# A two-layer vision tower on eight cores: masked products on VectorE, halved image loads, other banks in the last stage

### Which function is being tuned?

```python
def reference(x, ...):
    h = gelu(patches(x, width=25, stride=12) @ tok_weight + tok_bias)   # exact GELU, 82 tokens x 64
    # layer 0: attention with relu scores, divided by the row's count, causal
    n = layernorm(h)
    q, k, v = n @ Wq.T, n @ Wk.T, n @ Wv.T
    a = relu(where(causal, q @ k.T, 0)) / max(row, 1)
    h = h + (a @ v) @ Wo.T
    # layer 0: 6 experts of three layers (relu), best 2 by a router with a hidden layer
    n = layernorm(h)
    h = h + sum_over_top2(weight_e * (relu(relu(n @ w1[e] + b1[e]) @ w2[e] + b2[e]) @ w3[e] + b3[e]))
    # layer 1: causal softmax attention from compressed q and kv, 16 of 64 columns rotated (rope)
    n = layernorm(h)
    cq, ckv = n @ Wq_comp, n @ Wkv_comp
    q = concat(cq @ Wqc, rope(cq @ Wqr));  k = concat(ckv @ Wkc, rope(ckv @ Wkr));  v = ckv @ Wv
    h = h + softmax(causal(q @ k.T / sqrt(64))) @ v
    # layer 1: 8 experts of two layers (gelu), best 2, with a skip of their own
    n = layernorm(h)
    return h + n + sum_over_top2(weight_e * (gelu(n @ w1[e] + b1[e]) @ w2[e] + b2[e]))
```

### What does the change do?

Five things are done together. The spread of queries (layer 0) and keys (layer 1) is one product on VectorE with a mask of ones and zeros (`halves`, for keys with the score's scale in it), which writes the zeros as well; ScalarE's two half copies for each tile go, and so do the memsets of the eight tiles. The loads of images 1 to 3 are cut in two halves each, with a semaphore for either half, and the identity and the first bias come in a small load of their own ahead of them. In the second expert stage the banks of the attention, which has ended by then, take the transposed routing weights (quarters 1 to 3) and the sums of the odd quarters. The last quarter of that stage forms its sum with tokens on partitions, so that no copy and no turn follow it. The programs of all four engines are ordered anew; among this, the filler between the taps of image 0 waits for other memsets and is halved, and taps of images 1 and 2 stand where filler stood before.

```diff
+TOKEN_MAJOR = ((1, 3),)
...
+        "halves": np.kron(np.eye(2), np.ones((D, 1)))[:, [0, 1, 0, 1]].astype(np.float32) * np.array([1.0, 1.0, SCALE, SCALE], np.float32),
...
 
-PACK_EARLY = [("ident", (128,)), ("tok_bias", (1,)), ("ra_raw", (4, D)), ("relu_mask", (L,))]
+PACK_FIRST = [("ident", (128,)), ("tok_bias", (1,))]
+PACK_EARLY = [("ra_raw", (4, D)), ("halves", (4,)), ("relu_mask", (L,))]
...
+        def combine_bank(i, c):
+
+            return sa_front if i and c else o_bank
+
+        def sum_bank(i, c):
+
+            return sa_back if i and c % 2 else o_bank
+
+        def turned_sum(i, c):
+
+            return sum_bank(i, c)[0:L, 256:512]
+
+        def token_major(i, c):
+
+            return (i, c) in TOKEN_MAJOR
         sa_front, sa_back = bank(6), bank(7)
         sa_out = bank(7)[0:L, 0:Q * (D + 1)].rearrange("p (b d) -> p b d", d=D + 1)
...
+                def load_image(c, half):
+                    columns = slice(half * TAPS // 2, (half + 1) * TAPS // 2)
+                    sp.dma_start(image[c - 1][:, columns], A["image"][c - 1][:, columns]).then_inc(image_loaded[c][half], 16)
...
                     sp.dma_start(head[half][:], A[f"head{half}"]).then_inc(head_loaded[half], 16)
+                sp.dma_start(first[:], A["first"]).then_inc(first_loaded, 16)
+                load_image(1, 0)
                 sp.dma_start(early[:], A["early"]).then_inc(early_loaded, 16)
-                load_image(1)
-                load_image(2)
-                load_image(3)
+                load_image(1, 1)
+                for c in (2, 3):
+                    load_image(c, 0)
+                    load_image(c, 1)
                 load_moe(0)
                 sp.dma_start(late[:], A["late"]).then_inc(late_loaded, 16)
...
-                    for t in (*q0, *k1, *cp[0], *cp[1]):
+                    for t in (*cp[0], *cp[1]):
                         pool.memset(t[:], 0.0).then_inc(tiles_cleared, 1)
...
 
                 preps = [prepare(0), prepare(1)]
-                clear_weights()
                 clear_blank()
                 clear_tiles()
-                round_constants()
+                clear_weights()
                 root(0, 0)
                 root(0, 1)
+                round_constants()
+                go(preps[0], 3)
                 root(1, 0)
                 go(preps[0], 3)
+                root(0, 2)
+                go(preps[0], 3)
+                go(preps[1], 1)
                 round_causal()
-                go(preps[0], 5)
-                root(0, 2)
-                go(preps[0], 1)
+                go(preps[1], 1)
                 root(1, 1)
                 root(0, 3)
                 root(1, 2)
                 root(1, 3)
                 root(2, 0)
                 root(2, 1)
+                go(preps[1], 2)
                 root(3, 0)
                 root(2, 2)
...
-                def copy_apart(dst, src):
-                    for s in (0, 1):
-                        rows = slice(s * D, (s + 1) * D)
-                        ins = act.activation(dst[rows, :, s, :], src[rows].rearrange("p (j l) -> p j l", l=L), ACT.Copy)
-                    return ins
-
-                def ra_copy_q(c):
-                    act.wait_ge(tiles_cleared, N_TILES)
-                    act.wait_ge(ra_q_done, c + 1)
-                    copy_apart(q0[c], ra_xqo[:, 0:QCOLS]).then_inc(ra_q_ready, 1)
...
                 def copy_combine(i, c):
                     act.wait_ge(ct_turned[i], c + 1)
-                    act.activation(ct[i][c][:], o_bank[:, 0:QCOLS // 2].bitcast(BF16).rearrange("p (b l) -> p b l", l=L), ACT.Copy).then_inc(ct_ready[i], 1)
+                    act.activation(ct[i][c][:], combine_bank(i, c)[:, 0:QCOLS // 2].bitcast(BF16).rearrange("p (b l) -> p b l", l=L), ACT.Copy).then_inc(ct_ready[i], 1)
 
                 def copy_sum(i, c):
                     act.wait_ge(o_done[i], c + 1)
-                    act.activation(summed_out[c][:], o_bank[:, 0:QCOLS], ACT.Copy).then_inc(o_copied[i], 1)
+                    act.activation(summed_out[c][:], sum_bank(i, c)[:, 0:QCOLS], ACT.Copy).then_inc(o_copied[i], 1)
...
-                def copy_qk(c):
-
+                def copy_q(c):
                     act.wait_ge(qk_done, c + 1)
-                    act.activation(q1[c][:], sa_front[:, 0:QCOLS], ACT.Copy)
-                    for s in (0, 1):
-                        rows = slice(s * D, (s + 1) * D)
-                        ins = act.activation(k1[c][rows, :, s, :], sa_front[rows, QCOLS:2 * QCOLS].rearrange("p (j l) -> p j l", l=L), ACT.Copy, scale=SCALE)
-                    ins.then_inc(qk_ready, 1)
+                    act.activation(q1[c][:], sa_front[:, 0:QCOLS], ACT.Copy).then_inc(q_copied, 1)
 
...
-                        pe.wait_ge(image_loaded[c] if c else head_loaded[0], 16)
+                        pe.wait_ge(image_loaded[c][0] if c else head_loaded[0], 16)
                     if first == 0:
 
                         if c >= 2:
                             pe.wait_ge(stored, c - 1 if c == 2 else c)
                     for t in range(first, end):
-                        if c == 0 and t == HALF_TAPS:
-                            pe.wait_ge(head_loaded[1], 16)
+                        if t == HALF_TAPS:
+                            pe.wait_ge(image_loaded[c][1] if c else head_loaded[1], 16)
                         i, m = TAP[t]
                         for s in (0, 1):
                             mm = pe.matmul(conv_bank[c][s * D:(s + 1) * D, 0:QCOLS], tap_weights(t), tap_image(c, i)[:, :, s, m:m + L],
...
+                    if i == 0 or c == 0:
+                        wait(pe, added[2 * i + 1], c)
+                    elif c == 1:
+                        pe.wait_ge(sa_v_ready, NQ)
+                    else:
+                        pe.wait_ge(ct_ready[1], c)
                     for j in range(QPAIR):
-                        mm = pe.transpose(o_bank[:, j * L // 2:(j + 1) * L // 2].bitcast(BF16), cp[i][c][:, 2 * j:2 * j + 2, :].rearrange("p b c -> p (b c)"), ident16[0:L, 0:L])
+                        mm = pe.transpose(combine_bank(i, c)[:, j * L // 2:(j + 1) * L // 2].bitcast(BF16), cp[i][c][:, 2 * j:2 * j + 2, :].rearrange("p b c -> p (b c)"), ident16[0:L, 0:L])
                     mm.then_inc(ct_turned[i], 1)
...
                     pe.wait_ge(prepared[i], N_PREPARED[i])
+                    if i == 1 and c == 1:
+                        pe.wait_ge(added[2], NQ)
+                    elif i == 1 and c >= 2:
+                        pe.wait_ge(added[3], c - 1)
+                    bank_ = sum_bank(i, c)
                     for b in ((bo[0],) if i == 0 else (bo[1], bo_third)):
-                        pe.matmul(o_bank[:, 0:QCOLS], b[:], ct[i][c][:], start=(b is not bo_third), stop=False)
+                        if token_major(i, c):
+                            for j in range(QPAIR):
+                                pe.matmul(bank_[0:L, 128 * j:128 * j + 128], ct[i][c][:, j, :], b[:], start=(b is not bo_third and j == 0), stop=False)
+                        else:
+                            pe.matmul(bank_[:, 0:QCOLS], b[:], ct[i][c][:], start=(b is not bo_third), stop=False)
 
                 def sum_pair(i, c, k):
                     pe.wait_ge(hm_ready[i], c * NE[i] + k + 1)
-                    for s in (0, 1):
-                        mm = pe.matmul(o_bank[s * D:(s + 1) * D, 0:QCOLS], W[i]["wo"][:, k, :], last_hidden[i][c][k][:, s, :], start=False, stop=(k == NE[i] - 1))
-                    if k == NE[i] - 1:
+                    last = k == NE[i] - 1
+                    if token_major(i, c):
+                        for b in range(Q):
+                            j, s = divmod(b, 2)
+                            mm = pe.matmul(sum_bank(i, c)[0:L, D * b:D * b + D], last_hidden[i][c][k][:, s, L * j:L * j + L], W[i]["wo"][:, k, :], start=False, stop=(last and b == Q - 1))
+                    else:
+                        for s in (0, 1):
+                            mm = pe.matmul(sum_bank(i, c)[s * D:(s + 1) * D, 0:QCOLS], W[i]["wo"][:, k, :], last_hidden[i][c][k][:, s, :], start=False, stop=last)
+                    if last:
                         mm.then_inc(o_done[i], 1)
 
                 def turn_sum(i, c):
                     pe.wait_ge(o_copied[i], c + 1)
                     for j in range(QPAIR):
-                        mm = pe.transpose(o_turned[:, 128 * j:128 * j + 128], summed_out[c][:, L * j:L * j + L], ident)
+                        mm = pe.transpose(turned_sum(i, c)[:, 128 * j:128 * j + 128], summed_out[c][:, L * j:L * j + L], ident)
                     mm.then_inc(sum_turned[i], 1)
 
...
+                    pe.wait_ge(q_copied, c + 1)
+                    pe.wait_ge(k_spread, c + 1)
                     for j in range(QPAIR):
                         mm = pe.matmul(sa_front[0:L, 128 * j:128 * j + 128], xt[2][c][:, L * j:L * j + L], w_heads[:, 3, :], start=True, stop=True)
...
                 warm_up()
```

(175 more changed lines are left out.)

450 lines of the change are left out of this document (210 added, 240 removed).

### What did one profiled run look like?

How to read it: one execution, slowest core, us unless ns; L and a number is a source line. 1 busy time by engine, 2 the same in 40 slices (tenths; PEclk the granted TensorE clock), 3 DMA queues, 4 the chain that set the end, 5 groups by cost and what they waited for, 6 DMA issues and landing times.

```text
span 112.9 us, 2772 instructions; the slowest of 8 cores (109.9 to 112.9 us)
## 1 busy us (share of the span) xinstructions
PE 100.9 (89%) x936; PEld 86.0 (76%) x936; DVE 75.9 (67%) x424; ACT 57.9 (51%) x164; POOL 35.9 (32%) x77
## 2 busy tenths in 40 slices
PE   3949989999999999999999996999799998989930
PEld 3938777886798789898899895985788886858810
DVE  0000051294498999999889896599999899997610
ACT  5000141505288998486487375326858985242610
POOL 8970030037863303043021039816405005000000
PEclk9999999999999999999999999589999999999998
DMA  2989999991000000000000000000000000000100
GB/s 47 260 210 330 300 326 318 335 356 75 3 3 0 0 6 3 0 6 3 0 0 0 6 0 0 0 3 0 6 0 0 0 0 25 14 24 5 30 2 28
DMA packets 1645, 7.68 MB, mean 68 GB/s; under 512 B 152, under 2 KB 608, under 8 KB 1632
## 3 DMA queue, kind: packets, MB, share of 16 engines
q1 hardware_dynamic: 1632, 7.52, 21.5%
HBM read 7.18 MB, written 0.34 MB: 67 GB/s over the span
## 4 chain that ended last, share of the span: by engine, by line
PE 68%; DVE 11%; DMA 6%; ACT 5%; issue 3%; POOL 3%; DVEq 0%; ACTq 0%
PE bank L726 14%; PE bank L819 12%; PE bank L876 6%; DMA head<-head_dram 6%; PE bank L833 5%; PE bank L899 4%; POOL ln L384 3%; PE bank L864 3%; PE bank L767 3%; PE bank L741 2%; PE bank L774 2%; PE bank L906 2%; DVE h L1330 2%; DVE stats L1158 2%; PE bank L753 2%
## 5 line engine op out<-in xcount | busy, mean ns | idle before, releaser
L384 POOL TENSOR_TENSOR ln<-ln,power 82x4 f32<-82x4 f32 x16 | 17.5, 1095 | 52.7 <-DVE ln L1170 52.7
L819 PE MATMUL bank<-xt,moe_pack 128*128 128x164 f32 x112 | 21.3, 314 | 0.0
L1158 DVE BATCH_NORM_STATS2 stats<-h 82x6 f32<-82x64 f32 x64 | 9.6, 209 | 15.6 <-ACT h L462 15.3
L819 PEld LDWEIGHTS bank<-xt,moe_pack 128*128 128x128 f32 x112 | 16.3, 190 | 1.1 <-issue 0.5
L509 ACT ACTIVATE h<-bank,moe_pack 128x328 f32<-128x328 f32 x28 | 14.6, 529 | 4.7 <-PE bank L819 4.7
L1330 DVE TENSOR_TENSOR h<-bank,h 128x328 f32<-128x328 f32 x28 | 13.4, 493 | 1.9 <-PE bank L864 1.8
L726 PE MATMUL bank<-image,head 128*64 128x164 f32 x156 | 12.8, 307 | 0.0
L726 PEld LDWEIGHTS bank<-image,head 128*64 128x64 f32 x156 | 10.1, 136 | 1.1 <-issue 0.7
L876 PE MATMUL bank<-h,moe_pack 128*64 128x164 f32 x112 | 10.0, 312 | 0.0
L467 ACT ACTIVATE xt<-bank 128x164 f32<-128x164 f32 x16 | 4.8, 305 | 9.3 <-PE bank L741 9.2
L1178 DVE TENSOR_TENSOR xn<-xn,ln 82x256 f32<-82x256 f32 x16 | 7.2, 448 | 2.8 <-POOL ln L384 2.3
(11 more groups left out here) (156 smaller groups left out, 212.1 us busy)
## 6 DMA issues: line engine op xcount, KB each, us to landing
image<-image_dram SPq DMA_DIRECT2D x3, 1008.0 KB, 14.4
moe_pack<-moe_dram SPq DMA_DIRECT2D x1, 987.0 KB, 19.2
moe_pack<-moe_dram SPq DMA_DIRECT2D x1, 975.5 KB, 20.9
head<-head_dram SPq DMA_DIRECT2D x1, 728.0 KB, 6.8
head<-head_dram SPq DMA_DIRECT2D x1, 696.0 KB, 8.5
late<-late_dram SPq DMA_DIRECT2D x1, 370.0 KB, 19.4
out_dram<-result SPq DMA_DIRECT2D x4, 82.0 KB
early<-early_dram SPq DMA_DIRECT2D x1, 233.5 KB, 9.5
```

The lines of the kernel that those rows point to most:

```text
L384: pool.tensor_tensor(small_ln[i][c][:, 1, :], small_ln[i][c][:, 2, :], power[0:L, 0:1].broadcast_to([L, Q]), ALU.pow).then_inc(rooted[i], 1)
L819: mm = pe.matmul(both_images(hidden_bank(i, n))[:, s, :], W[i]["w1"][:, s, 2 * k:2 * k + 2, :].rearrange("p e h -> p (e h)"), xt[2 * i + 1 ...
L1158: ins = dve.bn_stats(st[:, b, :], h[c][:, b, :])
```

### What were the times without the change?

| what | value |
|---|---|
| time, median of 3 runs | 114.14 us (113.78 to 114.88) |
| time of the profiled execution | 114.9 us |
| span of its slowest core (core 1) | 112.9 us |
| spans of the cores | 109.9, 112.9, 110.0, 112.1, 110.5, 110.4, 110.8, 110.8 us |
| mean granted clock of the cores | 0.990, 0.981, 0.992, 0.982, 0.995, 0.993, 0.992, 0.996 |
| TensorE (PE) busy, slowest core | 100.9 us, 89% |
| VectorE (DVE) busy | 75.9 us, 67% |
| ScalarE (ACT) busy | 57.9 us, 51% |
| GpSimd (POOL) busy | 35.9 us, 32% |
| chain that ended last, by engine | PE 68%, DVE 11%, DMA 6%, ACT 5%, issue 3%, POOL 3% |

### What did the forecast say?

The prediction took TensorE as the bound where the change acts, VectorE close behind. From 114.1 us: front -2.3, masked products +1.0, bank -0.5, end -0.6 gave 111.7, shaded to 111.4 us; range 108.8 to 114.2.

### Did it help?

Change in run time: -3.9%.

| what | before | after |
|---|---|---|
| time, median | 114.51 us (113.78 to 115.56) | 110.66 us (109.53 to 111.85) |
| ratio, with its 95% interval | | 0.961 (0.949 to 0.973) |
| time of the profiled execution | 114.9 us | 110.04 us |
| span of its slowest core | 112.9 us (core 1) | 108.3 us (core 4) |
| spans of the cores | 109.9 to 112.9 us | 106.2 to 108.3 us |

The account below looks back on a forecast made before the run.

Parts of the forecast that it names:

- the front: Up to the first attention: half images land sooner, taps replace 0.7 us filler and 1.5 to 2 us gap; 2.3 us gained.
- the form of the last sum: At the end: the last quarter's copy and transposes, 0.32 and 0.43 us, leave the chain; 0.6 us gained.
- the masked products: In the middle: eight products of 493 ns go to VectorE, 3.9 us; 1 us charged.
- a clock loss: Slowest core, 70 to 80 us: granted clock 0.83, worth up to 1.7 us; left as is, forecast shaded 111.7 to 111.4 us.
- bank and end: Second expert stage no longer queues for one bank, about 0.5 us; last quarter's copy and transposes leave the chain, 0.6 us.
- the price of its shorter, more numerous products: At the end: smaller, more numerous products for the last sum give about 0.25 us of the gain back.
- the reason it gave for the clock: Near 70 to 80 us: clock loss left as it is, as more filler stands near there but less earlier.
- ScalarE was not the limit: In the middle: ScalarE loses sixteen short copies, but is not the limit.
- the four products for queries: In the middle: they fall early, where VectorE has room; the four for keys, 2 us, fall into its full stretch.
- The rival: Middle: key spreading keeps 3.9 us on the path, cancelling the front; second clock drop adds 1.7: 115.5 us; slower over 1%: 0.13.

### Why the forecast of faster was right, and where its sum was not

The forecast was 111.4 us from 114.1, and 110.66 us was measured (ratio 0.961, 0.949 to 0.973). The direction and the range held. That the number came so near is partly luck, as errors of the sum cancel: the front was to give 2.3 us and gave 1.0 us on the slowest cores, the form of the last sum 0.6 us and gave 0.25 us, while the masked products were charged 1 us and cost nothing. Two gains had no term: 1.4 us that the last stage won only by several parts of the change together, and a clock loss of 1.2 us that did not come, for which the forecast was shaded by 0.3 us.

**Main cause.** On the slowest cores the span fell by 4.6 us (112.9 to 108.3). Four marks on VectorE (the last add of the first attention, the last residual of the first experts, the last add of the second attention, the last result) divide it. The largest part, 2.1 us, came from the last expert stage, where further banks, new orders and routing done ahead together let TensorE work on later quarters instead of waiting. Another 1.6 us came from the stretch of the first experts, 1.2 us of which is a clock loss that did not come, and 1.0 us from the front.

**Last stage: 1.1 us predicted for bank and end, 2.1 us measured** (17.94 to 15.88 us from the last attention add to the last result, on every core). The starts of VectorE's four results, core 4 of the kernel before and then of the changed one, show the form of it:

```profile
90.57 0.42 DVE L1337 TENSOR_TENSOR result<-bank,both 82x256 f32<-82x256 f32 x1
96.11 0.42 DVE L1337 TENSOR_TENSOR result<-bank,both 82x256 f32<-82x256 f32 x1
101.24 0.42 DVE L1337 TENSOR_TENSOR result<-bank,both 82x256 f32<-82x256 f32 x1 [0.24 <-PE bank L883]
106.32 0.42 DVE L1337 TENSOR_TENSOR result<-bank,both 82x256 f32<-82x256 f32 x1 [1.41 <-PE bank L883]
```

```profile
92.82 0.41 DVE L1381 TENSOR_TENSOR result<-bank,both 82x256 f32<-82x256 f32 x1
99.97 0.41 DVE L1381 TENSOR_TENSOR result<-bank,both 82x256 f32<-82x256 f32 x1
102.20 0.42 DVE L1381 TENSOR_TENSOR result<-bank,both 82x256 f32<-82x256 f32 x1
104.09 0.42 DVE L1381 TENSOR_TENSOR result<-bank,both 82x256 f32<-82x256 f32 x1 [1.06 <-PE bank L898]
```

Before, a quarter's routing weights could not be turned until the residual of the quarter before had left the bank, and the results came 5.1 to 5.5 us apart. After, the first three come later and only the fourth earlier, the last three 1.9 to 2.2 us apart: TensorE works ahead on the first layers and the spreads of later quarters. From the last attention add to the end of the last result it is busy 16.63 of 18.37 us before and 15.74 of 16.29 us after (second number of each line, core 0 of either kernel):

```profile
87.76:106.13 18.37, 16.63 (x152) 12.92 (x148) 14.61 (x70) 8.50 (x23) 1.74 (x2) 1.00 0.05 15
```

```profile
87.97:104.26 16.29, 15.74 (x164) 13.58 (x160) 13.90 (x68) 7.85 (x21) 1.99 (x2) 1.00 0.05 15
```

Part of the drop in busy time is a first layer of 0.56 us that now runs before this stage; the stage ahead did not grow for it (12.87 and 12.91 us). What each part gives alone was tried. The banks alone, in the old kernel and order, gave 0.4 us (17.53 us), so the 0.5 us predicted for them was about right as a term by itself. The last sum with tokens on partitions gave 0.25 us and not 0.6. The prediction took 0.25 us for the price of its shorter, more numerous products, which no run shows: the last 24 of them take 1.76 us where twelve of the longer ones take 1.01 us, which eats most of the copy and the turn that they save. The other 1.4 us showed in no part alone: banks, last sum and new order put behind the old middle (the kernel before as it is up to the last softmax mix) took 18.10 us, as the routing weights of quarter 1 were ready too late and TensorE waited 1.39 us for them, with the first layer of 0.56 us still to do; from its first result on, this run keeps the changed kernel's pace. The old last stage behind the new middle took 19.06 us, 1.43 us of it a wait at the seam. The changed kernel with one bank put back took 22.28 us, so its orders need the banks. The 1.4 us come when the middle has the routing done ahead and the banks let TensorE use it. How they divide is not settled, because each of these two kernels also has losses of its own where old and new orders meet.

**Clock: left as it was but for 0.3 us, worth 1.2 us on the slowest core.** In the kernel before, two cores ran at half the clock for somewhat over 3 us (core 1 from 71 to 74 us) and took 31.34 us for the stretch of the first experts, which took the others 30.1. Windows of core 1 of the kernel before, with the time ahead of the fall, and behind them one of core 4 of the changed kernel (the second number is TensorE's busy time, the third from the end the granted clock; 0.50 is the lower of its two levels, 1.2 GHz):

```profile
68.00:70.00 2.00, 1.15 (x10) 0.66 (x9) 1.66 (x5) 1.24 (x4) 2.00 (x3) 1.00 0.00 0
...
71.00:72.00 1.00, 1.00 (x5) 1.00 (x5) 0.96 (x5) 0.49 (x2) 0.92 (x3) 0.50 0.00 0
```

```profile
68.00:70.00 2.00, 2.00 (x22) 1.96 (x22) 1.90 (x13) 1.31 (x4) 1.12 (x1) 1.00 0.00 0
```

Ahead of the fall TensorE was busy 1.15 of 2 us, waiting for a layer norm. All 24 cores that ran the stages between the attentions in their old order, in three kernels, have this gap, and five had the loss. On the 56 cores that ran the new order there, in seven kernels (one of them without the masked products), TensorE is busy at least 1.85 of any 2 us of that stretch, and none had the loss.

The step of the prediction that failed here is the reason it gave for the clock: it looked at the number of filler matmuls. Without the six late ones TensorE was busy only 1.09 of 2 us where they had stood, and no core of eight lost its clock there. What is left is the new order, in which the gap is filled; that the filled gap is the reason was not tried by itself. Each of the three executions with the old order had a core with the loss, but it sets the time only on a core that is among the slowest: in one of the three the slowest core had none. The new front has losses of its own: on 4 of the 40 cores that ran it the clock fell there (core 7 of the changed kernel was granted 0.57 from 8 to 12 us), each time after TensorE had waited 2.1 to 2.9 us for the first loads, and on none of 24 with the old front. Why some cores fall at the same gap and others do not stays open.

**Masked products: 1 us charged, none measured.** Eight products of about 0.49 us went to VectorE, which is busy 95% of the time between the attentions (40.66 of 42.75 us, core 0). With ScalarE's copies put back, the first stage there (first experts) was 0.8 us shorter and the second (second attention) 0.9 us longer: VectorE is the limit of the first and ScalarE of the second, where TensorE then waits 0.9 us instead of 0.2 for its softmax. The prediction said that ScalarE was not the limit; its mean of 51% hid that it was busy 79% of the second stage in the kernel before (10.21 of 12.87 us), and that it is busy there 86% after, even without the copies, and 92% with them. Nor did the four products for queries all fall early: the first began at 23.2 us and the last at 42.0 us, when VectorE was already full. The two stages together shrank by 0.3 us on undisturbed cores and by as much, to within 0.1 us, with the copies put back, so the order and not the product gave it.

**Front: 2.3 us predicted, 1.0 us measured on the slowest cores** (0.7 us by medians of the two profiles; over all kernels with the old and the new front, 45.6 us on 24 cores against 44.1 us on 40, 1.5 us). The mechanism was right and the size was not: the sum left out a wait for the images. Taps of images 1 and 2 do run in the gap that filler and waiting had (image 1's begin at 11.96 us instead of 15.33 us on the slowest cores), but on seven of eight cores they now wait for the images, 0.7 to 1.9 us. TensorE's waits on the slowest core of the changed kernel up to 46 us:

```profile
PE bank L731 <- DMA image<-image_dram: 1.9, 3, 0.7
PE bank L731 <- DMA head<-head_dram: 1.4, 1, 1.4
```

Before, none of the eight cores waited for an image. The halves are needed for the gain: with whole images the new order reached the last add of the first attention at 46.9 us, 2.1 us later than with halves and 1.4 us later than the old kernel; six of its eight cores also lost the clock there, and how much of the 2.1 us is the wait alone was not tried. The Trainium skill's page "DMA: Bandwidth & Descriptors", under "Measured", has the rule to batch transfers to at least 1 MiB for at least 75% of the peak, stated for loads issued from another engine than here. The traces agree in direction on the rate (266 GB/s with 504 KB halves after and 311 with 1008 KB images before, 8 to 16 us on the slowest cores), but not on what to do here: the halves came out 2.1 us ahead, as the first taps need only a part.

**The rival** that the prediction named, a full VectorE that carries the 3.9 us of masked products to the end, did not come: VectorE is busy 9.4 to 10 of each 10 us from 40 to 90 us on the slowest core, instead of 7.6 to 9.4, while the stages did not grow.

### What carries over to other kernels?

Judge who is the limit by stage and not by the page's mean: with the same copies given back to ScalarE, one stage gained 0.8 us and the next lost 0.9 us. A second buffer for a loop between engines paid little here (0.4 us) while every engine's order was still the one of the loop, and with new orders and inputs the stage won 2.1 us; look at which inputs the freed engine would need earlier, and have those made ahead. With a metric that takes the slowest of eight cores, look at every core's stages: a gap at which five of 24 cores lost 1.2 us touched every execution, and it set the time wherever that core was among the slowest.

### What did the runs show of the hardware?

The spread between cores arises in the stage that waits for loads: the first stage ends anywhere from 42.4 to 46.7 us on 40 cores with the same front, while the stages after it, with nothing to load, agree to 0.2 us unless the clock falls. A fall to half the clock came after stretches in which TensorE was busy 1.15 of 2 us (on 5 of 24 cores) and, with the new last stage behind the old middle, 0.95 of 2 us (on 3 of 8), and not on the other cores, whose timelines are nearly the same; one of 1.09 of 2 us, with the late filler left out, was followed by none on 8 cores.
